# A decoder layer on one core: the order of work in three steps of a loop and behind the loop

**Profiler page.** The page is one execution under the profiler, slowest core; times in us unless marked ns, Lnnn a source line. Parts: engine busy times, 40 slices in busy tenths (PEclk is TensorE's granted clock), DMA queues, the critical chain, the costliest instruction groups (busy, mean ns, idle before and its releaser), DMA issues.

```text
span 1013.1 us, 18530 instructions
## 1 busy us (share of the span) xinstructions
PE 987.2 (97%) x5652; PEld 859.6 (85%) x5652; DVE 714.5 (71%) x1710; ACT 517.7 (51%) x1276; POOL 555.0 (55%) x505
## 2 busy tenths in 40 slices
PE   8999999999999997999999999999999999899996
PEld 7888788899999986888888888888888888678785
DVE  5768676576556646978787878787888788842526
ACT  6755444442222236666666566666666666444260
POOL 0345867555345436856765666666656665851113
PEclk9999999999999998999999999999999999999998
DMA  7543444454444346333332333422343323300011
GB/s 270 176 157 125 157 156 161 152 212 143 167 167 158 123 133 210 96 108 107 106 121 86 98 106 109 127 88 94 101 125 110 98 78 105 115 1 1 1 42 41
DMA packets 57585, 119.81 MB, mean 118 GB/s; under 512 B 7232, under 2 KB 11328, under 8 KB 57536
## 3 DMA queue, kind: packets, MB, share of 16 engines
q1 hardware_dynamic: 57536, 119.19, 35.0%
HBM read 83.51 MB, written 35.65 MB: 118 GB/s over the span
## 4 chain that ended last, share of the span: by engine, by line
PE 74%; DVE 3%; POOL 1%; ACT 0%; issue 0%; POOLq 0%; DVEq 0%; ACTq 0%
PE psum L1850 20%; PE psum L1852 20%; PE psum L1851 20%; PE psum L1856 8%; PE psum L1857 3%; PE psum L2016 3%; POOL stat L918 0%; POOL wvq_lo L886 0%; DVE st L1760 0%; DVE smx L1758 0%; DVE acc L1684 0%; DVE pt L1394 0%; POOL cx_lo L886 0%; DVE xn_lo L1394 0%; DVE acc L1777 0%
## 5 line engine op out<-in xcount | busy, mean ns | idle before, releaser
L711 POOL TENSOR_TENSOR mix<-kf,mix 128x512 fp32r<-128x512 f32 x64 | 83.1, 1298 | 162.7 <-ACT mix L970 161.8
L1850 PE MATMUL psum<-mix,av_hi 128*128 128x256 f32 (+1 forms) x496 | 171.8, 346 | 0.0
L1850 PE MATMUL psum<-xn_lo,ext_hi 128*128 128x512 f32 x256 | 104.7, 409 | 3.0 <-DVE mix L1394 3.0
L1852 PE MATMUL psum<-xn_hi,ext_hi 128*128 128x512 f32 x256 | 100.9, 394 | 0.0
L1850 PEld LDWEIGHTS psum<-mix,av_hi 128*128 128x128 f32 x496 | 94.3, 190 | 7.5
L1851 PE MATMUL psum<-xn_hi,ext_lo 128*128 128x512 f32 x256 | 100.5, 393 | 0.0
L1184 ACT ACTIVATE smx<-smx,nmin 128x128 f32<-128x128 f32 x256 | 99.2, 394 | 2.2 <-DVE nmin L1492 2.2
L1852 PE MATMUL psum<-mix,av_hi 128*128 128x512 f32 x240 | 94.3, 393 | 0.0
L1851 PE MATMUL psum<-mix,av_lo 128*128 128x512 f32 x240 | 93.8, 391 | 0.0
L970 ACT ACTIVATE mix<-psum 128x512 fp32r<-128x512 f32 x70 | 41.7, 597 | 89.9 <-PE psum L1852 87.1
L1394 DVE TENSOR_TENSOR pt<-psum,pt 128x512 fp32r<-128x512 f32 x66 | 45.6, 691 | 59.4 <-ACT pt L970 59.4
(11 more groups left out here) (274 smaller groups left out, 3172.4 us busy)
## 6 DMA issues: line engine op xcount, KB each, us to landing
kf<-k_blocks SPq DMA_DIRECT2D x64, 256.0 KB, 2.7
wvq_hi<-v_blocks SPq DMA_DIRECT2D x64, 256.0 KB, 2.9
raw<-in_wk SPq DMA_DIRECT2D x16, 512.0 KB, 3.6
k_blocks<-far SPq DMA_DIRECT2D x32, 256.0 KB, 2.3
raw<-in_wv SPq DMA_DIRECT2D x16, 512.0 KB, 4.5
v_blocks<-rows SPq DMA_DIRECT2D x32, 256.0 KB, 2.2
raw<-in_wq SPq DMA_DIRECT2D x16, 512.0 KB, 3.2
raw<-in_wo SPq DMA_DIRECT2D x16, 512.0 KB, 3.3
```

What stands on the lines that cost most here:

```text
L711: g.tensor_tensor(dst_lo, src, dst_hi, ALU.subtract).then_inc(s_lo, 1)
L1850: mm(out, lhs(0), rhs(1), start=first, stop=False)
L1852: return mm(out, lhs(0), rhs(0), start=False, stop=last)
```

**Old kernel.**

| | before |
|---|---|
| median of three runs | 1015.81 us |
| the profiled execution's own time | 1014.95 us |
| its span in the trace | 1013.1 us |
| TensorE (PE) busy | 987.2 us, 97% |
| VectorE (DVE) busy | 714.5 us, 71% |
| GpSimd (POOL) busy | 555.0 us, 55% |
| ScalarE (ACT) busy | 517.7 us, 51% |
| DMA | 119.81 MB, 118 GB/s |
| mean granted clock of TensorE | 0.993 |

**Task.**

```python
def reference(x, ctx, mask, position_bias, ln_weight, w_q, w_k, w_v, w_out, gate_w, up_w, down_w, fc1_w, fc2_w, expert_w, gamma, beta):
    x = layernorm(x + autocorrelation_attention(x))      # rfft, top 6 lags, softmax, shifted rows
    # cross attention
    n = x * rsqrt(mean(x**2) + 1e-5) * ln_weight
    q, k, v = heads(n @ w_q.T), heads(ctx @ w_k.T), heads(ctx @ w_v.T)
    p = softmax(where(mask, q @ k.T + position_bias, -inf))
    y = x + where(mask, p, 0) @ v @ w_out.T
    x2 = layernorm(x + y)
    # feed forward
    r = sum(top_k(x2 @ gate_w, 2))
    h = relu(x2 @ up_w) ** 2
    u = h @ down_w + r * (x2 @ fc1_w @ expert_w @ fc2_w)
    return layernorm(x2 + layernorm(u) * gamma + beta)
```

**Change tried.** In steps 0 to 2 every engine gets an order of its own. SyncE loads the query weights of pair 1 and the output weights of pair 0 first. GpSimd waits for the probabilities of step 1 before the mask of step 2, and splits weights between keys, masks and values. ScalarE and VectorE, in steps 1 and 2, deal with the probabilities' parts ahead of the next query and the next softmax. TensorE's projection of step 3 waits for the last value product only. Behind the loop, the second head's output products stand ahead of the second and third transposes, the weight product is cut into two halves around the fourth, two additions stand around a low part, and GpSimd holds the split of a weight until two rows are normed.

```diff
@@ -636,11 +636,16 @@
 
             def pair_loads(g):
                 last = is_last(g)
+                if is_first(g):
+                    load_wq(1)
+                    load_wo(0)
                 if not last:
                     load_k(g + 1, 0)
                     load_v(g + 1, 0)
-                    load_wq(g + 1)
-                load_wo(g)
+                    if not is_first(g):
+                        load_wq(g + 1)
+                if not is_first(g):
+                    load_wo(g)
                 if is_first(g):
                     load_ffn(UP[0])
                     load_ffn(UP[1])
@@ -856,6 +861,22 @@
                 last = is_last(g)
                 for j in range(4):
                     n = 4 * g + j
+                    if is_first(g) and j < 3:
+                        k_lo(n + 2, j + 2 if j < 2 else 0)
+                        if j == 0:
+                            pool.wait_ge(s_probs_ready, 2)
+                            bias_and_mask(2, 0, 2)
+                            v_lo(2, 2)
+                        if j == 1:
+                            wq_lo(1, 0)
+                            v_lo(3, 3)
+                            bias_and_mask(3, 0, 3)
+                        if j == 2:
+                            wq_lo(1, 1)
+                            wo_lo(0)
+                            v_lo(4, 0)
+                            bias_and_mask(4, 1, 0)
+                        continue
                     if not (last and j >= 2):
                         g2, j2 = after(g, j, 2)
                         k_lo(n + 2, j2)
@@ -939,6 +960,7 @@
 
             y_power(0)
             y_power(1)
+            pool.wait_ge(s_x2_ready, 2)
             split_low(FC2)
             y_power(2)
             y_power(3)
@@ -1255,6 +1277,21 @@
                     n = 4 * g + j
                     if not (is_first(g) and j == 0):
                         attended_hi(n - 1, 8 * g - 4 + (4 if j == 3 else -4 if j == 0 else 0), prev(j))
+                    if is_first(g) and j in (1, 2):
+                        act.wait_ge(s_q_mm, j + 2)
+                        wq_hi(1, j - 1)
+                        k_hi(n + 2, *after(g, j, 2))
+                        act.wait_ge(s_a_mm, n)
+                        hi_of(s_t_mm, s_t_hi, n + 1, flat(pt[0]), psT[:, :])
+                        q_hi(n + 2, q_bank(n + 2))
+                        if j == 2:
+                            wo_hi(0)
+                            act.wait_ge(s_a_mm, n - j % 2)
+                        v_hi(n + 2, *after(g, j, 2))
+                        exps_of(n + 1, (j + 1) % 2)
+                        if j == 2:
+                            ffn_hi(UP[0])
+                        continue
                     if last and j == 3:
                         ffn_hi(EXPERT)
                         ffn_hi(FC2)
@@ -1706,6 +1743,15 @@
                         x2(1)
                         add_out(n - 2, 1, 3)
                         continue
+                    if is_first(g) and j in (1, 2):
+                        attended_rest(n - 1, prev(j))
+                        attended(n - 1, prev(j))
+                        probs_lo(n)
+                        lo_of(s_q_hi, s_q_lo, n + 3, qk[1][:, 0], q_bank(n + 2), qk[0][:, 0])
+                        softmax_in(n + 1, (j + 1) % 2)
+                        softmax_min(n + 1, (j + 1) % 2)
+                        softmax_out(n + 1, (j + 1) % 2)
+                        continue
                     softmax_in(n + 1, (j + 1) % 2)
                     if not (is_first(g) and j == 0):
                         attended_rest(n - 1, prev(j))
@@ -1794,9 +1840,9 @@
             x2_lo(1)
             x2(2)
             x2(3)
-            for i in range(2):
-                add_out(units - 2, i, 4 + i)
+            add_out(units - 2, 0, 4)
             x2_lo(2)
+            add_out(units - 2, 1, 5)
             x2_lo(3)
             for i in range(2):
                 add_out(units - 1, i, 6 + i)
@@ -1990,7 +2036,8 @@
                 else:
                     if isinstance(n, int) and n == 3:
                         pe.wait_ge(s_c[C12], GROUPS)
-                    pe.wait_ge(s_q_lo, n)
+                    else:
+                        pe.wait_ge(s_q_lo, n)
                 for c in range(DC):
                     last = mm3(out[:, :], lambda i: wq[i][:, hp, c, :],
                                lambda i: xn[i][:, c, hf * HALF:(hf + 1) * HALF], c == 0, c == DC - 1)
@@ -2129,9 +2176,11 @@
 
             def up(hf, o):
                 n = IC * hf + o
+                if n == 1:
+                    pe.wait_ge(s_o_add, 2 * (units - 1) + 1)
                 if n == 0:
                     pe.wait_ge(s_q_lo, units)
-                    pe.wait_ge(s_o_add, 2 * units)
+                    pe.wait_ge(s_o_add, 2 * (units - 2) + 1)
                     pe.wait_ge(s_x2_lo, HB)
                     for k in UP:
                         pe.wait_ge(*low_done(k))
@@ -2142,15 +2191,15 @@
                                lambda i: xn[i][:, c, half_cols(hf)], c == 0, c == DC - 1)
                 last.then_inc(s_up_mm, 1)
 
-            def fuse():
-                pe.wait_ge(*low_done(EXPERT))
-                pe.wait_ge(*low_done(FC2))
-                pe.wait_ge(s_a_lo, units)
-                for o in range(LC):
-                    for c in range(LC):
-                        last = mm3(banks[4 + o][:, :], lambda i: expert_turned[i][:, c, tile_cols(o)],
-                                   lambda i: wo[i][:, c, :], c == 0, c == LC - 1)
-                    last.then_inc(s_fused_mm, 1)
+            def fuse(o):
+                if o == 0:
+                    pe.wait_ge(*low_done(EXPERT))
+                    pe.wait_ge(*low_done(FC2))
+                    pe.wait_ge(s_a_lo, units)
+                for c in range(LC):
+                    last = mm3(banks[4 + o][:, :], lambda i: expert_turned[i][:, c, tile_cols(o)],
+                               lambda i: wo[i][:, c, :], c == 0, c == LC - 1)
+                last.then_inc(s_fused_mm, 1)
 
             def logits(hf):
 
@@ -2222,13 +2271,14 @@
             outputs(units - 2, PAIRS - 1, 4, (0, 1), (0,))
             x2_transposes(0)
             outputs(units - 1, PAIRS - 1, 6, (0,), (0,))
+            outputs(units - 2, PAIRS - 1, 4, (0, 1), (1,))
             x2_transposes(1)
-            outputs(units - 2, PAIRS - 1, 4, (0, 1), (1,))
             outputs(units - 1, PAIRS - 1, 6, (0,), (1,))
+            outputs(units - 1, PAIRS - 1, 6, (1,))
             x2_transposes(2)
-            outputs(units - 1, PAIRS - 1, 6, (1,))
+            fuse(0)
             x2_transposes(3)
-            fuse()
+            fuse(1)
             for hf in range(2):
                 up(hf, 0)
                 x_latent(hf)
```

**After the run.** About level: a run takes 0.32% less time than it did.

The kernel after takes 1011.38 us (median of eight runs, 1010.57 to 1012.35); the kernel before took 1015.07 beside it (eight runs, 1012.75 to 1016.05). The ratio is 0.9968, 95% interval 0.9957 to 0.9978: faster, by 2.2 to 4.4 us at 1015. Forecast were 1007.6 us, range 1004.6 to 1011.2. The profiled executions differ by 2.6 us in span (1013.1 and 1010.5 us); that of after was the slowest of its eight.

A forecast was written before the change was run, and what follows sets the result against it. TensorE was taken to bound the kernel (987.2 us busy of 1013.1). About 6 us from steps 0 to 2 and 2.3 us behind the loop, together about 8.2 us of 1015.8, gave 1007.6 us, range 1004.6 to 1011.2.

The forecast's parts named there:

- The new order of the loop's first three steps: Steps 0 to 2: of 11 us in waits and low clock, less 3, 1 and 1, about 6 us are won.
- The tail: Behind the loop: output products fill the normed rows' 2.8 us of waits, about 0.5 us remains; gain 2.3 us.
- The projection of step 3: In the loop: it no longer waits for the low part of step 2's queries, which removes 3.0 us.
- Attention of steps 1 and 2: TensorE's waits for the probabilities' low parts, 4.6 us before: an estimated 1.5 us left in each step.
- The scores of steps 1 and 2: No term of their own; the only wait estimated as left in steps 1 and 2 was 1.5 us in each.
- The clock: After the early waits, 7.1 us at 0.52 cost about 3.4 us; about 1 us deducted for the high clock's return.
- Step 3: In the loop: GpSimd holds the mask of step 4 behind a weight split, which may cost 1 us.
- The rival named in the forecast: GpSimd's fuller order in steps 0 to 3 moves pauses, clock stays low, tail's gain eaten: 1017.5 us; slower 0.03.

**Why the forecast was right in its direction and wrong in its size.**

The measured cause, outright: the kernel is faster mainly because of the work behind the loop. With that part of the change alone the old kernel took 1012.28 us against 1014.7, 2.4 us of the 3.2 to 3.7 that the whole change brings. The new order of the loop's first three steps, forecast at 6 us, is worth 0.5 to 1.3, an amount that the spread of the runs doesn't tell from nothing. It wins 3.7 us by step 2 and hands nearly all of it back by step 5. Hence 1011.38 us, where 1007.6 was forecast and 1011.2 was the end of the range.

- **The tail: right.** Forecast: 2.3 us, since the output products fill two waits of 2.8 us together, and the held GpSimd split frees a scaling that took 1.80 us. Measured: the stretch fell from 30.23 to 27.93 us; the second row's scaling took 0.54 us; 0.2 us of wait is left where 0.5 was forecast. (2.3 and the 6 of the loop's steps make 8.3, not the 8.2 that was summed; nothing hangs on it.)
- **The projection of step 3: right.** The wait of 3.0 us is gone; the projection starts at 377.51, right behind the transposes of step 0. GpSimd's hold ahead of the first mask spared VectorE the slowed multiply, as forecast: 0.69 us instead of 1.52.
- **Attention of steps 1 and 2: right.** 1.5 us of wait was estimated in each, 1.56 and 1.47 were measured. In step 2 it was 1.47 us in the old kernel, too; only step 1's, of 3.09, became shorter.
- **The scores of steps 1 and 2: the first step that failed, a term put at nothing.** The forecast left 3.0 us of wait in these two steps; 5.3 were measured. ScalarE and VectorE now make the probabilities' parts ahead of the next softmax, so the scores, which go to the bank that the softmax's row minimum reads, wait 1.11 and 1.12 us for that minimum. In step 2, where the clock was at 1.00 in both kernels, this is seen by itself: the step takes 8.28 us instead of 6.80, and 1.28 of these 1.48 us lie between the starts of the attention product and of the scores. (The other 0.2 lie mostly ahead of the next transposes, whose multiply took 1.53 us beside a GpSimd mask.) Another order of VectorE there, where it stood idle for 2.8 us ahead of the probabilities, wasn't tried, so that these 2.2 us can be had back is not shown.
- **The clock: the second step that failed.** The sum took off about 1 us "for the high clock's return if the shorter pauses keep it up", that is, counted on 2.4 of the 3.4 us that a granted clock of 0.52 had cost. The forecast puts that low stretch behind all three old pauses; it lay behind the first two (3.04 and 3.09 us), and behind the third, of 1.47, the clock was 1.00. The condition didn't hold: pauses of 1.56 and 1.11 us, with one attention product between (1.1 us), were followed by 5.64 us at 0.50, which cost 2.8 us, 1.8 more than allowed. With spare products (matmuls whose result nobody reads) in the pauses the clock stayed at 1.00 and the kernel took 1009.71 us; the transposes of step 2 came 2.45 us sooner, and the lead stayed. The Trainium skill says in "TensorE: Matmul & The Clock Gate", Part 1, that the half rate is the default and that activity releases it; by that rule the trace agrees, at 0.50 after the pauses and 1.00 with them filled.
- **Step 3: the third step that failed.** The sum allowed 1 us for a GpSimd mask that comes late. It didn't come late: it ended at 400.67 us, before VectorE's addition that reads it began, at 401.14. What cost was another thing, in steps 3 and 4, and 1.7 to 2.0 us: two GpSimd splits of 4.76 us together, beside which VectorE's small scaling takes 1.56 us instead of 0.16 and its multiply 2.63 instead of 0.69. Before, the same slow multiply ended 1.7 us ahead of need, so the profile showed no wait there; cutting the splits down in the old kernel moved nothing (ratio 0.9997). In the new kernel TensorE came to step 3 2.3 us earlier and the multiply ended 0.5 us later, which used that slack up. With the splits cut to 32 columns the new kernel took 1010.45 us, and with them whole but held until the multiply was done 1010.18. The Trainium skill's page "SBUF — State Buffer", section "Who interferes with whom", says that an instruction of VectorE with two SBUF inputs contends with a GpSimd instruction that reads SBUF, that the contention is an exclusive lock, and that the order of issue decides who blocks. The trace agrees: the multiply, with both inputs in SBUF, ends at 410.13, about half a microsecond behind the second split's end at 409.59, while an addition that reads PSUM, started 0.27 us into the first split, took its usual 0.68.
- **The three together account for most of the miss.** From the transposes of step 0 to those of step 5 the old kernel took 42.28 us and the new one 41.78, a gain of 0.5 where 6 was summed. Of these 5.5 us, 2.2 are the scores' waits, 1.8 the clock above its allowance, and 0.7 to 1.0 the meeting with the splits above its own; about 0.5 to 0.8 stay open.
- **A coincidence.** With the pauses filled and the splits cut, the kernel took 1007.56 us, as if the forecast of 1007.6 had come true. It is luck: with those two losses gone, the forecast's own terms (7.6 us of waits and 3.4 of clock, less 3.0 of waits left) make 8 us in these steps, and the gain was 4.8 (37.46 us). Of the 3.2 missing, 2.2 are the scores' waits, which the spare products filled and didn't shorten; the rest wasn't isolated. Step 2 took 8.3 us there as well.
- **The rival named in the forecast** (TensorE pauses as long, only elsewhere, and the clock stays low) described much of what steps 0 to 2 did; its price, a kernel slower than before, was wrong, since the tail's gain hung on none of it.

**What to carry to other kernels.**

A slow instruction that ends ahead of its need has a slack, and that slack is the most that moving the bounding engine forward can win there: look at the next steps for work slowed by a neighbour before counting a lead as kept. Shorter pauses need not give the clock back: here 1.56 and 1.11 us were still followed by 0.50, and with these pauses filled it stayed at 1.00; so price the clock by the pauses that stay, not by their old total. An engine's new order has to be followed to everything that waits for what it now does later, as the scores did here for the row minimum. Where a GpSimd operation and a VectorE one meet on the critical chain, a semaphore that lets VectorE's short one go first can be nearly as good as removing GpSimd's work.

**What was not expected of the hardware.**

The low clock falls differently in executions of the same steps. In the profile of the old kernel with only the part behind the loop changed, whose steps 0 to 2 are those of the kernel before, there were two stretches and not one (columns as above):

```profile
381.00:386.00 5.00, 5.00 (x13) 3.84 (x13) 2.67 (x3) 0.00 (x0) 2.19 (x2) 0.50 0.85 307
...
392.50:396.50 4.00, 4.00 (x17) 3.48 (x16) 3.90 (x14) 2.27 (x4) 2.93 (x4) 0.57 0.46 148
```

There steps 0 to 5 took 43.05 us instead of 42.28. In the old kernel with the splits cut there were two as well (0.50 from 379.9 to 383.3, 0.51 from 390.05 to 393.55), and 42.14 us. The new kernel's pauses of 1.47 and 1.12 us in step 2 were followed by 1.00 (397.33 to 401.28), and the same pauses in the new kernel with the splits held by 0.62 (396.00 to 400.50). So a kernel whose TensorE pauses now and then can pay a price that varies; that this makes up the spread of the kernel before (1012.7 to 1016.7 us in 21 runs) was not shown. A scaling of 128 x 4 elements can take ten times its usual time (1.56 us instead of 0.16) beside a GpSimd split: the size of an instruction tells little about what it pays there.
